# Common experts' second products with tokens stationary, and the units' results through memory

**Profiler page.** One profiled execution on the slowest core, in us unless ns is written; L12 is line 12 of the kernel. 1 busy time (PEld: TensorE's weight loads), 2 busy tenths in 40 slices (PEclk: granted clock), 3 DMA queues, 4 the chain that ended last, 5 costly groups with the idle time before them and its releaser, 6 DMA issues.

```text
span 102.8 us, 1449 instructions; the slowest of 8 cores (100.6 to 102.8 us)
## 1 busy us (share of the span) xinstructions
PE 97.6 (95%) x538; PEld 73.7 (72%) x538; DVE 43.0 (42%) x86; ACT 40.4 (39%) x77; POOL 19.4 (19%) x26
## 2 busy tenths in 40 slices
PE   6999999999999999999999999999999999999580
PEld 3444468873558896669996584966997997999570
DVE  0384869952000009512747000172421303599961
ACT  5215588060122237614836212861611202199100
POOL 1007773086330000024000000000000000082400
PEclk9999888888888888888888888888888888888887
DMA  2979899999999999986999970000000000000032
GB/s 52 251 246 296 267 364 360 322 344 325 341 341 357 341 344 316 284 341 128 309 325 249 310 287 10 0 6 0 0 0 0 0 0 0 6 0 0 0 132 73
DMA packets 4454, 18.83 MB, mean 183 GB/s; under 512 B 864, under 2 KB 1504, under 8 KB 2656
## 3 DMA queue, kind: packets, MB, share of 16 engines
q0 software_dynamic: 1728, 12.58, 37.3%
q1 hardware_dynamic: 2304, 5.84, 19.3%
q10 hardware_dynamic: 416, 0.32, 1.0%
HBM read 18.22 MB, written 0.52 MB: 182 GB/s over the span
## 4 chain that ended last, share of the span: by engine, by line
PE 88%; DVE 8%; issue 1%; ACT 0%; POOL 0%; DVEq 0%; ACTq 0%; POOLq 0%
PE hid L310 16%; PE out_bank L331 13%; PE hid L398 9%; PE hid L363 9%; PE job_bank L423 8%; PE hid L445 8%; PE out_bank L347 7%; PE job_bank L378 6%; PE hid L437 4%; DVE twin_h L874 2%; DVE h_lo L699 2%; PE hid L410 2%; PE job_bank L347 2%; DVE twin_h L878 1%; DVE twin_h L880 1%; PE job_bank L432 1%
## 5 line engine op out<-in xcount | busy, mean ns | idle before, releaser
L699 DVE SCALAR_TENSOR_TENSOR h_lo<-hid,h_hi 128x256 fp32r<-128x256 f32 (+1 forms) x26 | 13.6, 526 | 22.7 <-ACT h_hi L549 21.8
L549 ACT ACTIVATE h_hi<-hid 128x256 fp32r<-128x256 f32 (+1 forms) x26 | 12.0, 465 | 15.7 <-PE hid L310 12.8
L717 DVE TENSOR_TENSOR home_lo<-raw,home_hi 128x1024 fp32r<-128x1024 f32 (+1 forms) x12 | 13.5, 1134 | 6.7 <-ACT home_hi L581 6.5
L310 PE MATMUL hid<-x_hi,home_hi 128*128 128x256 f32 (+1 forms) x40 | 14.4, 360 | 0.0
L310 PE MATMUL hid<-x_lo,home_hi 128*128 128x256 f32 (+1 forms) x40 | 13.2, 330 | 0.0
L310 PE MATMUL hid<-x_hi,home_lo 128*128 128x256 f32 (+1 forms) x40 | 13.2, 330 | 0.0
L581 ACT ACTIVATE home_hi<-raw 128x1024 fp32r<-128x1024 f32 (+1 forms) x12 | 11.7, 984 | 1.2 <-DMA raw<-swi_in 1.2
L310 PEld LDWEIGHTS hid<-x_hi,home_hi 128*128 128x128 f32 x40 | 8.8, 219 | 2.1 <-issue 1.3
L363 PEld LDWEIGHTS hid<-xs_raw,raw 128*128 128x128 f32 x64 | 9.0, 223 | 0.6 <-issue 0.5
L363 PE MATMUL hid<-xs_raw,raw 128*128 128x128 f32 x64 | 9.3, 309 | 0.0
L289 POOL TENSOR_TENSOR twin_h<-e_out,gate 128x512 f32<-128x512 f32 x1 | 1.3, 1295 | 42.5 <-DVE gate L860 42.5
(11 more groups left out here) (108 smaller groups left out, 159.6 us busy)
## 6 DMA issues: line engine op xcount, KB each, us to landing
raw<-swi_in SPq DMA_DIRECT2D x4, 256.0 KB, 6.5
raw<-swo_in SPq DMA_DIRECT2D x2, 512.0 KB
raw<-swi_in SPq DMA_DIRECT2D x1, 1024.0 KB
raw<-swo_in SPq DMA_DIRECT2D x1, 1024.0 KB, 7.8
g_sb<-g_in SPq DMA_DIRECT2D x1, 768.0 KB
x_raw<-x_in SPq DMA_DIRECT2D x2, 256.0 KB, 4.4
out<-twin_h ACTq DMA_DIRECT2D x1, 256.0 KB, 2.3
out<-twin_h SPq DMA_DIRECT2D x2, 128.0 KB, 1.7
```

The source lines that it names most:

```text
L310: mm = pe.matmul(hid[q % HIDS][:, 0:n], w[:, o:o + P], x[:, c, x0:x0 + n], start=(c == 0 and i == 0), stop=(c == DC - 1 and i == 2))
L549: act.activation(to, frm, ACT.Relu).then_inc(hid_taken, 1)
L699: dve.scalar_tensor_tensor(out=to, in0=frm, scalar=0.0, in1=upper_part.bitcast(F32), op0=ALU.max, op1=ALU.subtract).then_inc(h_lo_done, 1)
L717: dve.tensor_tensor(lo[:, a:b], src[:, a:b], hi[:, a:b].bitcast(F32), ALU.subtract).then_inc(w_lo_done, 1)
```

**Timings so far.**

- time, median of 3 runs: 104.56 us (104.53 to 105.06)
- the profiled execution's own time: 104.96 us
- its span on the slowest core (core 1): 102.8 us (cores: 100.6 to 102.8)
- TensorE matmul busy: 97.6 us, 95%
- VectorE, ScalarE, GpSimd busy: 43.0, 40.4, 19.4 us
- granted TensorE clock, mean: 0.830
- moved by DMA: 18.83 MB
- share of the last chain: TensorE, VectorE: 88%, 8%

**Computes.**

```python
def _dense(x, wi_, wo_):
    return jax.nn.relu(x @ wi_) @ wo_
# x (64, 64, 256); wi (5, 256, 1024); wo (5, 1024, 256); g1 (768, 256); g2 (256, 3); all float32
s0 = _dense(x, swi[0], swo[0])
s1 = _dense(x, swi[1], swo[1])
h = jax.nn.relu(jnp.einsum('bsd,bdf->bsf', x, wi[type_label]))
eo = jnp.einsum('bsf,bfd->bsd', h, wo[type_label])
gate_in = jnp.concatenate([eo[:, 0], s0[:, 0], s1[:, 0]], axis=-1)
w = jax.nn.softmax(jax.nn.relu(gate_in @ g1) @ g2, axis=-1)[:, :, None, None]
out = x + eo * w[:, 0] + s0 * w[:, 1] + s1 * w[:, 2]
```

**Patch.** Common experts' second products now keep the tokens' hidden values stationary and stream the weights, so that their results come by tokens, in four blocks of 128 tokens. B's halves use separate columns of `h_hi` and `h_lo`. The input is read a second time, by tokens. The units' results are no longer turned: GpSimd stores each to rows of a scratch in memory (`e_rows`), which is read back whole. Only the first tokens' results are turned for the gate (`turn_gate_in`). With a gate weight per token on its partition, each term of the sum is one instruction of VectorE (`add_term`); ScalarE and GpSimd take no part in it.

```diff
-KNOWN = 6
+BLOCKS = TOK // P
...
+B_FILL = (19, 21, 22, 23, 24, 25, 26, 28, 29, 31, 32, 35, 36, 37, 38, 39)
+G_KNOWN, G_FIRST, G_HIDDEN, G_LOGITS = 27, 30, 33, 34
...
+    e_rows = dram("e_rows", [TOK, D], kind="Internal")
+    out = dram("out", [BLOCKS, P, D], kind="ExternalOutput")
...
+        A_to = [out_bank[k // 2][:, k % 2 * D:(k % 2 + 1) * D] for k in range(BLOCKS)]
+        B_to = [o[:, 0:D] for o in (*out_bank, *job_bank)]
+        gate_parts = job_bank[1][:, 0:D]
...
+            sp.wait_ge(hid_full, T2_KEEP + 2)
+            sp.dma_start(x_tok, xt_in).then_inc(xt_loaded, 16)
+            for u in range(4):
+                sp.wait_ge(e_written[u], 16)
+            sp.dma_start(e_out[:, :, :], e_rows.rearrange("(k p) d -> p k d", p=P)).then_inc(e_loaded, 16)
+            for k in (2, 3):
+                sp.wait_ge(out_done, 1 + k)
+                sp.dma_start(out[k], acc[:, k, :]).then_inc(stored, 16)
+            sp.wait_ge(stored, 16 * 3)
...
-            pool.wait_ge(gate_step, 4)
-            pool.wait_ge(e_done, B)
-            pool.tensor_tensor(by_token(acc, 1), by_token(e_out, 1), gate_of(0), ALU.mult).then_inc(pool_step, 1)
-            pool.wait_ge(pool_step, 1)
-            pool.tensor_tensor(by_token(acc, 1), by_token(acc, 1), by_token(x_raw, 1), ALU.add).then_inc(pool_step, 1)
-
-            pool.wait_ge(pool_step, 2)
-            pool.wait_ge(s_weighed, B)
-            pool.tensor_tensor(by_token(acc, 1), by_token(acc, 1), by_token(s_out, 1), ALU.add).then_inc(pool_step, 1)
+
+            pool.wait_ge(e_rows_named, 1)
+            for u in range(4):
+                pool.wait_ge(unit_copied, u + 1)
+                to = bass.IndirectOffsetOnAxis(row_to[:, UNIT_PLACE[u] // 2:UNIT_PLACE[u] // 2 + 1], 0)
+                pool.indirect_dma_start(e_rows, to, unit_out[u % 2][:, :], None).then_inc(e_written[u], 16)
...
             def project_A(f):
                 pe.wait_ge(w_lo_done, A_WO + 1 + f // FOUR)
                 pe.wait_ge(h_lo_done, splits_to(f))
-                for m in range(DC):
-                    o = f * D + m * P
-                    for i, (w, h) in enumerate(((home[1][0], h_hi), (home[1][0], h_lo), (home[1][1], h_hi))):
-                        mm = pe.matmul(out_bank[m][:, :], w[:, o:o + P], h[:, f, :], start=(f == 0 and i == 0),
-                                       stop=(f == FC - 1 and i == 2))
+                for k in range(BLOCKS):
+                    for i, (h, w) in enumerate(((h_hi, home[1][0]), (h_lo, home[1][0]), (h_hi, home[1][1]))):
+                        mm = pe.matmul(A_to[k], h[:, f, k * P:(k + 1) * P], w[:, f * D:(f + 1) * D],
+                                       start=(f == 0 and i == 0 and k % 2 == 0), stop=(f == FC - 1 and i == 2), skip_group_check=True)
                 mm.then_inc(a_used, 1)
 
-            def project_B(s, chunks=range(DC)):
+            def project_B(s, *blocks):
                 half, f = divmod(s, FC)
                 if s == 0:
                     pe.wait_ge(s_drained, 1)
-                if s == FC:
-                    pe.wait_ge(parts_kept, 1)
                 if half == 0 and f % FOUR == 0:
                     pe.wait_ge(w_lo_done, B_WO + 1 + f // FOUR)
-                pe.wait_ge(h_lo_done, splits_to(b_fill(s)))
-                for m in chunks:
-                    o = f * D + m * P
-                    for i, (w, h) in enumerate(((home[0][0], h_hi), (home[0][0], h_lo), (home[0][1], h_hi))):
-                        mm = pe.matmul(B_to[half][m], w[:, o:o + P], h[:, f, 0:HTOK],
-                                       start=(f == 0 and i == 0 and not (m and half == 0)),
-                                       stop=(f == FC - 1 and i == 2), skip_group_check=True)
-                mm.then_inc(b_used, 1)
+                pe.wait_ge(h_lo_done, splits_to(B_FILL[s]))
+                for k in blocks or (2 * half, 2 * half + 1):
+                    if s == FC:
+                        if k == 2:
+                            pe.wait_ge(unit_copied, DUO2 + 1)
+                        else:
+                            pe.wait_ge(parts_kept, 1)
+                    for i, (h, w) in enumerate(((h_hi, home[0][0]), (h_lo, home[0][0]), (h_hi, home[0][1]))):
+                        mm = pe.matmul(B_to[k], h[:, f, k * P:(k + 1) * P], w[:, f * D:(f + 1) * D],
+                                       start=(f == 0 and i == 0), stop=(f == FC - 1 and i == 2))
+                    if f == FC - 1:
+                        mm.then_inc(block_done, 1)
...
-            def turn_unit(u):
-
-                pe.wait_ge(unit_copied, u + 1)
-                for m in range(DC):
-                    t = pe.transpose(unit_bank(u)[:, m * P:(m + 1) * P], unit_out[u % 2][:, m * P:(m + 1) * P], eye[:, :])
-                t.then_inc(unit_turned, 1)
...
+            def turn_gate_in(q, rows):
+
+                hid_free(q)
+                for j, row in enumerate(rows):
+                    t = pe.transpose(hid[q % HIDS][:, j * GROUP:(j + 1) * GROUP], row, eye[0:GROUP, 0:GROUP])
+                t.then_inc(hid_full, 1)
...
             def gate_known():
 
                 pe.wait_ge(g_loaded, 48)
-                pe.wait_ge(e_done, B)
+                pe.wait_ge(unit_copied, TWINS2 + 1)
+                pe.wait_ge(hid_taken, G_KNOWN + 1)
                 for j in range(GROUPS):
-                    mm = pe.matmul(job_bank[0][j * GROUP:(j + 1) * GROUP, 0:D], (e_out, s_out)[j // DC][:, j % DC, 0:GROUP],
-                                   g1_sb[:, j, :], start=True, stop=True, tile_position=(0, j * GROUP), skip_group_check=True)
+                    pe.matmul(gate_parts[j * GROUP:(j + 1) * GROUP, :], gate_in[:, j, :], g1_sb[:, j, :],
+                              start=True, stop=True, tile_position=(0, j * GROUP), skip_group_check=True)
 
             def gate_first():
 
-                pe.wait_ge(first_done, 1)
+                pe.wait_ge(hid_taken, G_FIRST + 1)
                 for j in range(DC):
-                    mm = pe.matmul(job_bank[0][j * GROUP:(j + 1) * GROUP, 0:D], s_first[:, j, :], g1_sb[:, 2 * DC + j, :],
+                    mm = pe.matmul(gate_parts[j * GROUP:(j + 1) * GROUP, :], gate_in[:, GROUPS + j, :], g1_sb[:, GROUPS + j, :],
                                    start=False, stop=True, tile_position=(0, j * GROUP), skip_group_check=True)
-                mm.then_inc(gate_pe, 1)
-
-            def gate_fold():
+                mm.then_inc(parts_done, 1)
...
-            for s in range(LAG, FC + 1):
+                mm.then_inc(hid_full, 1)
+
+            for s in range(LAG, FC - 1):
                 hidden_B(s)
-                if s < FC:
-                    project_B(s - LAG)
-                if s == KNOWN:
-                    gate_known()
+                project_B(s - LAG)
+            pe.wait_ge(e_loaded, 16)
+            turn_gate_in(G_KNOWN, [a[0:GROUP, 0, m * P:(m + 1) * P] for a in (e_out, s_out) for m in range(DC)])
+            hidden_B(FC - 1)
+            project_B(FC - 1 - LAG)
+            gate_known()
             for s in range(LAG, FC):
-                project_B(s)
+                project_B(s, 0)
+            hidden_B(FC)
+            project_B(LAG, 1)
+            project_B(LAG + 1, 1)
+            pe.wait_ge(first_done, 1)
+            turn_gate_in(G_FIRST, [s_first[:, m * P:(m + 1) * P] for m in range(DC)])
+            project_B(LAG + 2, 1)
+            project_B(LAG + 3, 1)
             hidden_B(FC + 1)
             gate_first()
             hidden_B(FC + 2)
-            gate_fold()
+            gate_hidden()
             project_B(FC)
             gate_logits()
-            hidden_B(FC + 3)
-            project_B(FC + 1)
-            hidden_B(FC + 4)
-            hidden_B(FC + 5)
-            project_B(FC + 2)
-            hidden_B(FC + 6)
-            project_B(FC + 3)
-            hidden_B(FC + 7)
-            for m in range(DC):
-                for s in range(2 * FC - LAG, 2 * FC):
-                    project_B(s, (m,))
+            for s in range(FC + 3, 2 * FC):
+                hidden_B(s)
+                project_B(s - 2)
+            project_B(2 * FC - 2, 2)
+            project_B(2 * FC - 1, 2)
+            project_B(2 * FC - 2, 3)
+            project_B(2 * FC - 1, 3)
...
-                    act.wait_ge(unit_turned, u - 1)
+                    act.wait_ge(e_written[u - 2], 16)
...
-            def to_batches(u):
-
-                act.wait_ge(unit_turned, u + 1)
-                frm = unit_bank(u)[:, 0:D].rearrange("p (m r) -> p m r", m=DC)
-                for i in range(2):
-                    act.activation(by_batch(e_out, batches[UNIT_PLACE[u] + i]), frm[:, :, i * S:(i + 1) * S], ACT.Copy).then_inc(e_done, 1)
...
+            relu_B(4)
+            relu_B(5)
+            relu_B(6)
+            take(G_KNOWN, gate_in[:, 0:GROUPS, :], hid[G_KNOWN % HIDS][:, 0:P].rearrange("p (j t) -> p j t", t=GROUP), ACT.Copy)
+            relu_B(7)
+            relu_B(8)
```

(144 more changed lines are left out.)

75 lines of the change are left out of this document (16 added, 59 removed).

**Predicted.** TensorE was taken to bound the kernel, never idle from 10 to 95 us. The terms -1.0 - 1.05 - 0.43 + 0.5 + 0.3 gave -1.7 us, so 102.9 us, between 101.8 and 104.5 us.

**Effect.** The edit hardly moved the run time (-0.43%).

| | before | after |
|---|---|---|
| time, median of 22 runs each | 105.0 us (104.53 to 105.49) | 104.86 us (103.95 to 106.81) |
| ratio after to before, with its 95% interval | | 0.9957 (0.9938 to 0.9977) |
| the profiled execution's own time | 104.96 us | 106.81 us |
| its span on the slowest core | 102.8 us (core 1) | 104.6 us (core 7) |
| span of core 4 | 102.3 us | 101.9 us |

The kernel became about 0.45 us faster (0.4%), not 1.7 us.

A forecast was written before the change was run, and what follows sets the result against it.

The forecast's parts named there:

- Taking the turns of the units' results out of TensorE: On TensorE, four turns of the units' results, two transposes of together 0.26 us each, go away: 1.0 us less.
- VectorE's hold on TensorE: Near the end, TensorE's idle time for the last lower part, behind a slow VectorE sum, disappears: 1.05 us less.
- The single sum at the end: Behind the last matmul, one instruction remains in place of a multiplication and an addition: 0.43 us less.
- the turns of the gate's inputs: Ahead of the gate, six added TensorE transposes of 32 columns: 0.8 us at most, taken as 0.5 us more.
- The wait for memory: Before the gate, units' results return from memory at 76.5 to 77.5, wanted near 77: 0.3 us of wait.
- turning common expert A's second products round is free: In the common experts, matmuls cost the same columns either way round, so the turning round itself adds nothing.

**Why the prediction was wrong.**

The prediction was 102.9 us, 1.7 us less than before, in a range of 101.8 to 104.5 us; measured are 104.86 us against 105.0 us in medians, and a ratio of 0.9957. The direction was right. The main cause of the outcome: what the change takes off TensorE and VectorE at the right places, some 2.8 us, it gives back in four places, some 2.5 us, of which the forecast had 0.8 us. On core 4 of the two profiled executions, whose span went from 102.3 to 101.9 us:

| | us |
|---|---|
| TensorE's products of common expert A start earlier | -0.06 |
| four turns of the units' results no longer made (0.26 each, see below) | -1.04 |
| VectorE no longer holds TensorE: the last 24 matmuls of the second products took 4.54 us then, 3.29 us now | -1.25 |
| one sum of 0.48 us behind the last matmul, not two instructions and their gap | -0.40 |
| the gate's last product, four matmuls then, 0.56 us, now 0.41 us | -0.15 |
| turns of the gate's inputs, 0.46 + 0.25 us, and 0.22 + 0.21 us more for the matmuls behind them | +1.14 |
| wait for the units' results to come back from memory | +0.54 |
| last store, from 2.16 to 2.79 us behind the last sum | +0.63 |
| common expert A's second products, 13.26 us where they were 13.05 us | +0.21 |
| sum | -0.38 |

**Taking the turns of the units' results out of TensorE was forecast at 1.0 us and gave 1.0 us.** The forecast took all four at 0.26 us. The third took 0.42 us, but the 0.16 us more were not its own: it stood behind matmuls on a tile of 64 columns, and without it the four transposes that follow take them over, 0.68 us in place of 0.52. The chain of core 4 before, and then the timeline of core 4 after, where the last line ends 0.68 us behind the one above it:

```profile
60.75 2.26 PE hid L398 x8
63.01 0.42 PE job_bank L432 x2
63.43 0.52 PE hid L410 x4
...
60.29 2.33 PE L397 MATMUL hid<-raw,xs_raw 128*64 128x512 f32 x8
62.55 0.75 PE L409 MATMUL hid<-eye,twin_h 128*128 128x128 f32 x4
```

**VectorE's hold on TensorE, forecast at 1.05 us, did go**: no core has that wait, and with the slower matmul right behind it it was worth 1.25 us. **The single sum at the end was forecast to save 0.43 us and saved 0.40 us.** These steps were right, the hold somewhat under-sized.

**Two steps carry most of the miss, some 0.63 us each on core 4. The first is one that the sum did not have: the last stores, put at nothing without a reason.** Before, the two small stores left 1.5 us apart, and the large one 1.1 us ahead of them. The change lets VectorE finish all four blocks in one go, so a store of 256 KB and two of 128 KB leave within 1.3 us, on all cores, and the time from the last sum to the end grew from 2.1 to 2.2 us on every core to 2.5 to 3.1 us. That the crowding does it, and not the way in which the rows lie, is shown on two other chips: with the first two blocks summed early, so that their store left 2.3 us ahead of the last sum and not 0.8 us, it was 2.07 to 2.42 us on all 24 profiled cores of three runs, and with the stores unchanged it was 2.2 to 2.35 us on cores whose neighbour ended over 1.3 us apart and up to 2.94 and 3.13 us on neighbours that ended within 1.2 us of each other (the mildest such pair had 2.27 and 2.54 us). That neighbours share a path to memory is what this pattern suggests; it is not shown. The Trainium skill, HBM Reference, says at its start that memory is shared by pairs of cores, with about 358 GB/s for each when both stream. The trace agrees in so far as no core goes above that: in the busiest us of the last stores core 4 moved 321 GB/s and core 1 342 GB/s, where before it was 212 and 250. But cores whose neighbour stored at another time moved up to 344 GB/s in such a us and still needed only 2.2 to 2.35 us, so the rate of a core does not tell the two cases apart, and which part of the path the neighbours share stays open.

**The second is the turns of the gate's inputs, mis-sized: 0.5 us forecast, 1.14 us measured.** The transposes themselves took 0.71 us, 0.2 us above the forecast; what was left out is that the next group of six matmuls then takes 1.02 us in place of 0.80. With the turns made on full 128-row tiles, that group fell from 0.91 to 0.71 us at the higher clock of that chip, so it is the change of the tile's shape that costs 0.20 us. The chain of waits of the kernel before could have told it: there the six matmuls behind a unit's turn, a full tile, take 0.80 us, and behind the gate's products, on tiles of 32 columns, 1.01 us.

**The wait for memory was forecast as a near meeting with 0.3 us of wait, and was 0.5 to 1.3 us** on the cores with an even clock. The mechanism was right, and so was the landing, at 76.9 us on core 4 in the forecast 76.5 to 77.5, though by two errors that nearly cancel: the read-back took 3.8 us where 3 had been estimated from a store of half its size, while the scattered store, at 2.5 us with the issue inside it, was quicker than the 3 us that had been put down for both. What was off is the other side: TensorE was there at 76.4 us, not 77, since it had been freed of all the turns before. On two chips with a higher granted clock the same wait is 1.0 to 2.8 us: TensorE's work between the last unit and the gate gets shorter there, and the way through memory does not. With the wait taken out (the read-back from rows that were there already, so that the units' results are left out, nothing else changed) it was 0 on all eight cores, and in a pair of kernels with the early store that differed in it alone the median span of cores of like clock fell from 97.30 to 95.90 us. The Trainium skill, DMA: Bandwidth & Descriptors, section "Anatomy of one DMA", puts the fixed part of one DMA that GpSimd issues at about 2 us, most of it the receipt of the write; this case's 2.5 us for the scattered store of 128 KB agree. A way through memory has a second transfer behind the first, here 3.8 us more.

**That turning common expert A's second products round is free was nearly right**: twelve matmuls of 256 columns take 1.60 us where six of 512 took 1.58 us, 0.21 us over the eight blocks of hidden features.

With wait and crowding both taken out, the cores of like clock ran 1.55 us faster than those of the kernel before on one chip (95.90 against 97.45 us; cores at a mean clock of 0.96 or more 1.5 us). The table above without those two rows gives 1.55 us too, at another clock. It is near the forecast 1.7 us, but for other reasons than forecast: the gate's turns cost 0.6 us more and common expert A's products 0.2 us, and VectorE's hold and the gate's last product gave 0.35 us more. What stays open: how large the sum would be at the clock of the main result, as no run with those edits had it; and whether on the faster chips the change as it is makes the kernel slower. There the medians of like cores with the wait taken out (96.60 us), with the early store (97.30 us) and with both (95.90 us), against 97.45 us before, give 0.55 us slower if the two losses add up; the kernel with full 128-row turns, on cores at a mean clock of 0.96 or more, was 0.35 us faster than before (93.25 against 93.6 us), which speaks against it; and the medians over all cores on the other chip are 97.15 against 95.85 us, mixed with another wait.

**What to carry to other kernels.**

A result that goes out to memory and comes back is on the path twice: price the store, the read-back and both ends, here 6.4 us from the store's issue on, against the moment when its reader will want it after the change, not before it. Work that a change lets end together also leaves together: look at when each store is issued, as a last store that took 2.2 us took 2.5 to 3.1 us in company, and sending what is ready between the last lower parts delayed none of them. And price a small instruction between large ones by what the next group takes, not by itself: 0.25 us of turns cost 0.46 us.

**What had not been expected of the hardware.**

Behind the wait for the read-back the granted clock of TensorE fell on some cores. The windows of core 7 of the kernel after, which had waited 1.8 us (us; busy us of each engine; clock; DMA share; GB/s):

```profile
76.00:78.00 2.00, 0.51 (x4) 0.29 (x3) 0.42 (x1) 0.13 (x1) 0.00 (x0) 0.81 0.59 150
78.00:80.00 2.00, 1.74 (x13) 1.70 (x14) 0.00 (x0) 0.50 (x2) 0.00 (x0) 0.78 0.00 0
80.00:82.00 2.00, 2.00 (x14) 0.96 (x12) 0.42 (x1) 0.17 (x1) 0.00 (x0) 0.50 0.03 8
82.00:84.00 2.00, 2.00 (x12) 2.00 (x13) 0.00 (x0) 0.00 (x0) 0.00 (x0) 0.63 0.00 0
```

The clock goes to 0.50, the lower of its two levels of 1.2 and 2.4 GHz, while TensorE is busy again, and the time from the gate's first turns to the second ones is 7.6 us against 6.4 us on cores 0 to 5. It is not the rule: core 2 waited 1.3 us and kept its clock, core 6 waited 1.3 us and lost it; on the other chips it fell behind waits of 1.6, 1.8 and 2.5 us and stayed at 1.00 behind 2.1 and 2.8 us.

Chips granted different clocks to the same kernel: 0.83 in the mean of every core in the profiled execution of the kernel before, and 0.90 to 0.97, from core to core and execution to execution, on the two chips of the experiments. The faster ones are not the steadier ones: the kernel before took 100.6 to 106.8 us on the first of these two, and 104.5 to 105.5 us in the 22 runs of the main result.
